# Eight query groups instead of twelve on the two-pass way of an attention and feed-forward layer

**Trace summary.** How to read it: one execution, slowest core, us unless ns; L and a number is a source line. 1 busy time by engine, 2 the same in 40 slices (tenths; PEclk the granted TensorE clock), 3 DMA queues, 4 the chain that set the end, 5 groups by cost and what they waited for, 6 DMA issues and landing times.

```text
span 2993.4 us, 53832 instructions; the slowest of 8 cores (2966.8 to 2993.4 us)
## 1 busy us (share of the span) xinstructions
PE 2557.4 (85%) x15686; PEld 1059.2 (35%) x15686; DVE 2157.4 (72%) x2962; ACT 1720.2 (57%) x2514; POOL 1027.4 (34%) x1156
## 2 busy tenths in 40 slices
PE   0266888888888899999999999999899998999998
PEld 0121222222222344444444444444344443444443
DVE  2234676788886778777777877777787787877763
ACT  1355898656567655555555555555565555555531
POOL 2112789977996122122222222121122221212210
PEclk7588899878899899999999999999999999999999
DMA  9977687333332677777887767877687897778652
GB/s 169 206 191 208 192 219 218 113 91 94 99 101 68 108 149 141 134 135 140 156 151 133 133 137 139 149 149 139 131 141 146 150 146 135 134 138 154 134 102 67
DMA packets 968362, 421.79 MB, mean 141 GB/s; under 512 B 921616, under 2 KB 923152, under 8 KB 963984
## 3 DMA queue, kind: packets, MB, share of 16 engines
q1 hardware_dynamic: 930832, 298.53, 53.6%
q0 software_dynamic: 37248, 119.82, 14.6%
HBM read 180.91 MB, written 25.21 MB: 69 GB/s over the span
## 4 chain that ended last, share of the span: by engine, by line
PE 50%; DVE 17%; issue 15%; ACT 9%; DMA 5%; SPq 2%; POOL 1%; DVEq 1%; ACTq 0%; POOLq 0%
PE psF L737 11%; PE psF L703 9%; PE psF L713 8%; DVE smf L885 6%; PE psF L762 6%; PE psF L773 5%; PE psF L800 4%; PE psF L817 3%; PE psF L786 3%; DVE smf L998 3%; ACT stg L1138 2%; DMA w<-Wq 2%; ACT ptb L1112 2%; ACT stg L1144 2%; DVE stg L939 2%
## 5 line engine op out<-in xcount | busy, mean ns | idle before, releaser
L1112 ACT ACTIVATE ptb<-psF,smf 128x1024 bf16<-128x1024 f32 x640 | 712.6, 1114 | 743.6 <-DVE smf L885 735.2
L885 DVE TENSOR_REDUCE smf<-psF 128x1 f32<-128x1024 f32 x640 | 778.7, 1217 | 128.5 <-PE psF L800 127.4
L998 DVE TENSOR_REDUCE smf<-psF 128x2 f32<-128x1024 f32 x384 | 461.1, 1221 | 198.2 <-PE psF L817 193.3
L713 PE MATMUL psF<-w,xr 128*128 128x512 fp8e4 x2048 | 532.8, 382 | 25.2 <-DVE stg L928 24.7
L737 PE MATMUL psF<-w,stg 128*128 128x512 fp8e4 x1984 | 505.3, 390 | 30.3 <-DVE stg L928 30.2
L703 PE MATMUL psF<-w,xr 128*128 128x512 fp8e4 x2048 | 530.9, 380 | 0.0
L1165 ACT ACTIVATE ptb<-psF 128x512 bf16<-128x512 f32 x768 | 418.7, 617 | 170.9 <-PE psF L762 166.2
L1291 POOL TENSOR_TENSOR osb<-osb,smf 128x260 f32<-128x260 f32 x160 | 101.9, 637 | 963.0 <-ACT osb L1126 962.6
L762 PE MATMUL psF<-tb,lat_b 65*128 65x512 bf16 (+1 forms) x768 | 321.7, 423 | 15.7 <-ACT ptb L1165 15.0
L928 DVE SCALAR_TENSOR_TENSOR stg<-stg,psF 128x512 f32<-128x512 f32 x256 | 175.2, 685 | 219.4 <-ACT stg L1138 218.7
L773 PE MATMUL psF<-ptb,latv_b 128*128 128x512 bf16 x768 | 312.5, 422 | 8.0 <-ACT tb L1101 3.8
(11 more groups left out here) (106 smaller groups left out, 2341.5 us busy)
## 6 DMA issues: line engine op xcount, KB each, us to landing
stg<-WdT SPq DMA_DIRECT2D x64, 512.0 KB, 4.7
xr<-x POOLq DMA_DIRECT2D x33, 512.0 KB, 4.9
stg<-x SPq DMA_DIRECT2D x32, 512.0 KB, 5.3
stg<-WgT POOLq DMA_DIRECT2D x32, 512.0 KB, 5.5
stg<-WgT POOLq DMA_DIRECT2D x16, 1024.0 KB, 7.7
stg<-WuT SPq DMA_DIRECT2D x32, 512.0 KB, 6.1
stg<-WuT POOLq DMA_DIRECT2D x16, 1024.0 KB, 6.8
stg<-x POOLq DMA_DIRECT2D x31, 512.0 KB, 6.1
```

The source lines that it names most:

```text
L713: m = pe.matmul(fbank(up_use(u)), xqT[tc % 2][:, dc * 128:(dc + 1) * 128], wu8[:, dc * NI + isl * 512: dc * NI + (isl + 1) * 512], start=( ...
L885: ve.tensor_reduce(negu[:, v % 32:v % 32 + 1], bank(slot_bank["unit", v], 2), axis=AX.X, op=ALU.max, negate=True).then_inc(*v_unit.up(v))
L998: ve.tensor_reduce(mx[n % 2].rearrange("pp (x c) -> pp c x", c=8)[:, c, j * 2: j * 2 + 2], bank(slot_bank["s1", k1], 2).rearrange("pp (h k ...
L1112: ac.activation(pr[r % 3][:, o:o + 1024], bank(slot_bank["unit", v], 2), AF.Exp, bias=negu[:, v % 32:v % 32 + 1]).then_inc(*a_unit.up(v))
```

**Timings so far.**

| what | value |
|---|---|
| median of 3 runs | 3007.8 us (2985.8 to 3153.32) |
| profiled execution | 2994.97 us |
| its span, slowest core | 2993.4 us |
| PE, DVE, ACT, POOL busy | 85%, 72%, 57%, 34% |
| maximum pass (L817) | starts at 203.2 us, last at 937.2 us |
| first unit (L800) | 980.5 us |
| row join on POOL (L1291, L1294, L1297, L1308), 1200 to 1600 us | 634, 451, 298, 359 ns each |
| down-weight rounding on DVE (L872, L874), 650 to 1000 us | 1326, 1654 ns each |

**Task.**

```python
xn = _layernorm(x)                       # x: (8, 4096, 1024)
# attention, 8 heads of 256, keys and values from a latent of 64
q = (xn @ Wq.T).reshape(b, t, 8, 256)
kv_latent = xn @ Wkv_down.T
k = (kv_latent @ Wk_up.T).reshape(b, t, 8, 256)
v = (kv_latent @ Wv_up.T).reshape(b, t, 8, 256)
attn = softmax(einsum('bqhd,bkhd->bhqk', q, k) * 256 ** -0.5)
out = einsum('bhqk,bkhd->bqhd', attn, v).reshape(b, t, 2048) @ Wo.T
# feed-forward; act_quant rounds each row to +-127 steps, weight_quant to -1, 0, 1
gate = silu(bitlinear(xn, w_gate))       # w_gate, w_up: (4096, 1024)
up = bitlinear(xn, w_up)
ffn = bitlinear(gate * up, w_down)       # w_down: (1024, 4096)
y = x + out + ffn
```

**Change tried.** Two constants change. NW, the number of groups on the two-pass way, goes from 12 to 8. LATE0, the position of the first unit, follows from it (846 before, 590 after), and so does the number of units NU (640 before, 768 after). G0, the position from which the token loop runs, was LATE0 + 2 = 848 and is LATE0 + 258 = 848. END_A, the end of the units, is 2147 both times. The weight roundings keep their positions. Tiles 8 to 11 take their attention output by a DMA transpose of u2_d rather than from u_d.

```diff
--- before.py
+++ after.py
@@ -48,13 +48,13 @@
 
 
 LAG = 76
-NW = 12
+NW = 8
 NT2 = 2 * NW
 LATE0 = 64 * NW + LAG + 2
 NU = 32 * (NTC - NW)
 NROW = NU // 4
 PV_LAG = 13
-G0 = LATE0 + 2
+G0 = LATE0 + 258
 END_A = LATE0 + 2 * NU + PV_LAG + 8
 PAUSE = 12
 QUOTA_A = 5980
```

**After the run.** New time over old: 1.039, so slower.

The kernel became slower: the ratio of the two kernels is 1.039, with a 95% interval of 1.029 to 1.049. The median of all runs is 3150.6 us against 2997.7 us, but in two of the four runs after one die ran at a lower clock, and the ratio leaves such runs out; the two others took 3108.3 and 3112.3 us, and the profiled execution is the second of them.

A forecast was written before the change was run, and what follows sets the result against it. GpSimd's program was to bound the moved stretch: 200 to 215 us to position 777 plus 60 gives 260 to 275, so about 270 us, token loop some 35 us later, kernel 3030 us, range 2980 to 3085.

The forecast's parts named there:

- Where the loss would arise: Between position 512 and the first products: token loop unchanged behind position 848, starting some 35 us later, kernel end likewise.
- The break-even: From position 512: 43 us without maximum pass, then 235 us for 128 moved units, 1.84 us each, before they cost anything.
- Which limit ends last: Moved stretch: GpSimd's pieces, loads and rows take 200 to 215 us to position 777, lighter positions add 60: 260 to 275.
- the term of the rows: GpSimd in the moved stretch: 23 rows at 2.3 to 3 us, joins serializing with the next row's copy, 53 to 69 us.
- The VectorE loop: Moved units: reduction, exponential, matmul and signals through two bank pairs, 1.6 us a unit, about 240 us with down-weight roundings.
- The transposes: Moved units: queue at 66.6% of all engines with a pair each 5.9 us; pairs at 3.7 us beside weight loads near full.

**Why the prediction was wrong.**

The prediction was 3030 us, between 2980 and 3085 us; the two faster runs took 3108 and 3112 us, a ratio of 1.039 (1.029 to 1.049).

**The main cause.** In the moved positions the units need GpSimd twice for each row (the join of four partial sums, and the row's end), and GpSimd was already rounding the gate and up weights there, in pieces of 8 us. With the 25 pieces from position 512 on left out (a short clearing stands in the place of each), and all else kept, the kernel took 3031 us, a ratio of 1.010 (1.006 to 1.014), and the stretch from the last maximum-pass score to the first product of the token loop fell from 392 to 313 us; the same positions took about 288 us before the change. So 78 of the 103 us come from GpSimd's pieces. With the loads of those weights left out too, the stretch was 294 us and the kernel 3011 us (1.003, 1.001 to 1.006): some 20 us more are DMA, which is seen only once GpSimd is out of the way.

**Where the loss would arise: right in the main.** The prediction said that the token loop keeps its positions and its length, and that the whole effect is a later start, by some 35 us. The mean start moved by 92.5 us, from 971.8 to 1064.3 us. The gate products took 1971 us from first to last before and 1972 us after on core 0, but 1972 and 1993 us on core 2, the slowest one after.

**The break-even: right within about 10 us.** It gave 43 us for the positions without a maximum pass and 235 us for the units before they cost anything, 278 us; the trace of before has about 288 us for these positions.

**Which limit ends last: right. Its size: wrong, and this is the step that failed.** The prediction named GpSimd's program as the slowest of three. It summed 17 weight pieces, 10 us of loads and 23 rows to 200 to 215 us from the first unit to the last weight piece, and put 60 us behind that. On core 0 the last piece ended 274 us after the first unit (1005.1 against 731.5 us), and 68 us followed. GpSimd was busy for 208 of the 274 us. That this agrees with the predicted sum is luck: the pieces took 162 us and not 136, and the rows 36 us and not 53 to 69. The other 66 us it stood idle. Two things were wrong:

- The count of pieces. By position 18 pieces stand from the first unit on, not 17, and GpSimd was behind its positions: the 78 positions without a maximum pass take 43 to 54 us and hold seven pieces, 56 us of work. 20 whole pieces and the end of another were left, and the units stood 32 us at their second transpose, which waits for a GpSimd operation behind earlier pieces. With eight pieces moved behind that operation the standstill went, but the time from the first unit to the first product fell only from 342 to 333 us, since the pieces had still to be done.
- The waits. The sum took GpSimd as busy without a break, but for a little waiting within the term of the rows. In the 342 us GpSimd stood 77 us ahead of the joins, for the copy of the row's sums, and about half of that lies ahead of its last piece. VectorE closes the loop: the reciprocal of a row stands in its program ahead of the next maxima, so a join that waits behind a piece holds the maxima, the exponentials and in the end the next copy, for which GpSimd then waits itself. VectorE stood 68 us ahead of the 30 reciprocals. With the same pieces cut in three, so that a join mostly waits behind one operation of 2.1 to 2.9 us and not behind a piece of 8, the stretch fell by 24 us and the ratio to 1.028 (1.024 to 1.031).

**The VectorE loop: undersized too.** The loop of maximum and exponential was put at 1.6 us a unit and at 240 us with the 16 down-weight roundings. Its own terms, 128 times 1.6 and 16 times 3.0 us, add up to 253 us, and with pieces and loads left out the units took 252 us to the first product. It did not matter here.

**The transposes: rightly named, not in the sum.** Beside the weight loads they come "near full", the prediction said; without GpSimd's pieces the DMA share in 750 to 950 us was 0.99, and 20 us went when the loads went.

**The clock.** It was not among the terms. It fell to 1.2 GHz (0.51 of full in 750 to 950 us, 0.88 in the same stretch before), with TensorE busy for 72 of 200 us where it had been 166. When extra matmuls on all 128 partitions brought the mean up to 0.79, the stretch did not change (393 against 392 us), so no cost of the fall can be seen while GpSimd sets the pace. The profiled kernel's slowest core has one more loss of another kind: cores 2 and 3 had a granted clock of 0.81 from 2917 us nearly to the end, and the tail of the token loop, from the last unit to the last gate product, took 100 us there where it took 83 us on the six other cores. What brought that on was not tried. The miss does not rest on it: the longest span of the six others is 3091.6 us, also over the range.

About 5 us of the 103 us stay unexplained. The low clock (0.52) was still there with pieces and loads left out, and whether it costs them is open.

**What to carry to other kernels.**

Before moving work into a stretch, write down for each in-order engine the work that already stands there, also that of an engine whose share of the span is low: GpSimd was busy for 34% of the span, but for 173 of 200 us (750 to 950 us, core 0) among these very positions before the change. If two engines hand a small result to and fro (join, reciprocal, end), a long operation in front of either stops both, and through the second one everything that stands behind it. A sum of busy times is then a lower bound; look in the trace for how long the small operations would wait.

**What the hardware showed that was not expected.**

- A filler of matmuls with 64 partitions left TensorE's granted clock at 0.50 (1.2 GHz) for the whole stretch, though TensorE was busy 178 of 200 us, and lengthened the stretch by 44 us (435 against 392 us). The same number of matmuls with 128 partitions brought it to 0.79 with TensorE busy 131 of 200 us. Each filler took 631 ns (median) in the first case and 379 ns in the second.
- The granted clock was at neither of its two levels on some cores. Cores 2 and 3 after, of the four of one die, had 0.81 in the tail, while core 0 of that die had 0.98:

```profile
2950.00:3050.00 100.00, 100.00 (x410) 42.09 (x409) 44.65 (x73) 17.51 (x24) 8.42 (x16) 0.81 0.28 65
```

```profile
2950.00:3050.00 100.00, 96.78 (x509) 44.19 (x508) 59.94 (x100) 29.14 (x38) 10.43 (x20) 0.98 0.35 81
```

  The first line is core 3, the second core 0 (same columns as above). The Trainium skill, in "TensorE: Matmul & The Clock Gate", section "Seeing it yourself", tells of a limiter that takes a whole die to 13/16, which is 0.8125, when a third core of it runs dense matmuls. The value agrees. That the whole die goes together does not agree with these two lines. In the kernel with the filler on 64 partitions cores 0 and 1 had 0.81 for 160 us, from 1776 us on, and their gate products took 1988 us from first to last where those of the other cores took 1972 to 1975 us; here too it was two cores of the four.
- With the weight loads gone the DMA share hardly fell (0.99 to 0.94). The queue that GpSimd issues into, with those loads, went from 11.2% to 2.2% (core 0, 750 to 950 us), but the queue with the transposes rose from 87.5% to 91.3%. The transposes ran closer together: 49 against 53 in these 200 us, 2.10 us a unit with the loads, 1.97 us without (269 and 252 us for 128).
- GpSimd's comparisons are dear. Each of the two comparisons of a piece (L1262 and L1263, 128x1024, f32 in, bf16 out) took 2.9 us, while GpSimd's scaling and shift of a tile of the same size (L1325, f32 in and out) took 1.19 us. Whether the comparison or the type of the output makes the difference was not tried.
